# A four-layer decoder kernel: joint statistics in one attention, three stages laid out anew, split loads and stores

## What was changed

In L1_xattn, where both a first and a second normalisation fall in a step, VectorE does both statistics interleaved at the head of its step with one `negmean` for both, GpSimd does one add, one power and one product on two columns, `kblock` is built before `v`, and ScalarE writes `held` by a second scale and shift. L1_ffn becomes five stages deep: ScalarE normalises and scales, GpSimd rounds, buffers are doubled. L2_ffn's first pass keeps norm and scores; its shared MLP moves into the search, which takes two bits a step by three counts (16 steps). `x` is loaded with one semaphore for its first eighth and one for the rest, awaited on VectorE at tile 8, at the start and after both routed stages; the relative table is prepared in the first block. The last MoE stage stores each quad of the output as it is done. The relative-bias block and the closing store block are gone.

```diff
+        both = c.paired(it)
+        if both:
+            after(pool, c, "mv_done", it, 0)
+            nc.gpsimd.tensor_tensor(k.vareps[:, par, :], k.moments[:, par, :, 1], k.eps[:, 0:1].broadcast_to([P, 2]),
+                                    ALU.add).then_inc(start.did["var_done"], 1)
+            after(pool, c, "var_done", it, 0)
+            nc.gpsimd.tensor_tensor(k.rstd[:, par, :], k.vareps[:, par, :], k.half_power[:, 0:1].broadcast_to([P, 2]),
+                                    ALU.pow).then_inc(start.did["rstd_done"], 1)
+            after(pool, c, "rstd_done", it, 0)
+            nc.gpsimd.tensor_tensor(k.nmr[:, par, :], k.negmean[:, par, :], k.rstd[:, par, :],
+                                    ALU.mult).then_inc(start.did["nmr_done"], 1)
...
+            masks = k.key_scale[:, keys.a, :].rearrange("p (h o) -> p h o", o=1).broadcast_to([P, GH, P])
+            nc.gpsimd.tensor_tensor(k.kblock[:, b2, :, :], kT, masks, ALU.mult).then_inc(keys.did["kblock_done"], 1)
         if guarded is not None:
-            if start is None:
-                after(pool, c, "v_raw", it, 3)
+            after(pool, c, "v_raw", it, 3)
+            pool_pause(k, pool, guarded.did["guard_pause"], 6, guarded.tile)
...
-                else:
-                    nc.gpsimd.tensor_copy(kept, k.xn[:, b1, :]).then_inc(norm.did["held_done"], 1)
...
+            if start.name == "L1_xattn":
+                nc.scalar.activation(k.held[:, start.columns()], k.x[:, start.columns()], ACT.Identity,
+                                     scale=k.rstd[:, par, 0:1], bias=k.nmr[:, par, 0:1]).then_inc(start.did["held_done"], 1)
...
+        after(dve, c, "z_loaded", it, back, each=16)
+        nc.vector.tensor_tensor(post, k.z[:, par, :], k.held[:, part.columns()], ALU.add).then_inc(part.did["post_sum"], 1)
+        after(dve, c, "nmr_done", it, 3)
+        nc.vector.bn_stats(k.stats[:, par, :], k.x[:, start.columns()]).then_inc(start.did["mv_part"], 1)
+        after(dve, c, "post_sum", it, back)
+        nc.vector.memset(k.pause[:, 1:2], 0.0)
+        nc.vector.bn_stats(k.post_stats[:, par, :], post).then_inc(part.did["post_mv_part"], 1)
+        after(dve, c, "mv_part", it, 0)
+        nc.vector.memset(k.pause[:, 0:1], 0.0)
+        nc.vector.bn_aggr(k.meanvar[:, par, :], k.stats[:, par, :]).then_inc(start.did["mean_done"], 1)
+        after(dve, c, "post_mv_part", it, back)
+        nc.vector.memset(k.pause[:, 2:3], 0.0)
+        nc.vector.bn_aggr(k.post_meanvar[:, par, :], k.post_stats[:, par, :]).then_inc(part.did["post_mean_done"], 1)
+        after(dve, c, "mean_done", it, 0)
+        after(dve, c, "post_mean_done", it, back)
+        nc.vector.tensor_scalar(k.negmean[:, par, :], k.moments[:, par, :, 0], -1.0, None,
+                                ALU.mult).then_inc(start.did["mv_done"], 1)
...
@@ bitlinear_pass @@
+                    t, b = it - 3, 1 - par
...
+                    pool_pause(k, pool, k.b_pause_h, 5, t)
+                    for q in range(4):
+                        nc.gpsimd.tensor_scalar(k.b_hq[:, b, q, :], k.b_h[:, b, q, :], MAGIC, QMAX, ALU.subtract,
+                                                ALU.min).then_inc(k.b_hq_done, 1)
...
+                    pool_pause(k, pool, k.b_pause_x, 6, t)
+                    nc.gpsimd.tensor_scalar(k.b_xq[:, b, :], k.b_xn[:, b, :], MAGIC, QMAX, ALU.subtract,
+                                            ALU.min).then_inc(k.b_xq_done, 1)
...
-                    dve.wait_ge(k.b_hchain, after)
-                    for q in range(4):
-
-                        if positive(4 * t + q - 3):
-                            dve.wait_ge(k.b_hT_psum, 4 * t + q - 3)
-                        nc.vector.tensor_scalar(k.b_hq[:, q, :], k.b_h[:, q, :], MAGIC, QMAX, ALU.subtract,
-                                                ALU.min).then_inc(k.b_hq_done, 1)
...
-                    quad_norm(k, dve, m, k.x, it, par, xn)
...
-                    for q in range(4):
-                        nc.vector.tensor_scalar(xn[:, q * P:(q + 1) * P], xn[:, q * P:(q + 1) * P], k.b_xinv[:, q:q + 1],
-                                                MAGIC, ALU.mult, ALU.add).then_inc(k.b_qchain, 1)
...
-                    nc.vector.tensor_scalar(k.b_xq[:, par, :], xn, MAGIC, QMAX, ALU.subtract,
-                                            ALU.min).then_inc(k.b_xq_done, 4)
...
-                    t = it - 2
+                        xn = k.b_xn[:, b, q * P:(q + 1) * P]
+                        nc.scalar.activation(xn, xn, ACT.Identity, scale=k.b_xinv[:, q:q + 1],
+                                             bias=k.magic[:, 0:1]).then_inc(k.b_xr_done, 1)
...
+                    for q in range(4):
+                        nc.scalar.activation(k.b_xn[:, par, q * P:(q + 1) * P], k.x[:, bass.ds((4 * it + q) * P, P)],
+                                             ACT.Identity, scale=k.q_rstd[:, par, q:q + 1],
+                                             bias=k.q_nmr[:, par, q:q + 1]).then_inc(k.f_xn, 1)
...
@@ dense_moe_pass @@
+                if active(it, 2, ends):
+                    t = it - 2
+                    sp.wait_ge(k.m_res, t + 1)
+                    sp.dma_start(k.d["out"][bass.ds(t * QW, QW), :].rearrange("(q p) c -> p q c", p=P),
+                                 k.x[:, bass.ds(t * QW, QW)].rearrange("p (q c) -> p q c", q=4)).then_inc(k.stored, 16)
...
@@ score_pass @@
-def shared_pass(k, ps, m, r):
+def score_pass(k, ps, m, r):
...
+                    quad_moments(k, dve, m, k.x, it, par)
...
+                if active(it, 1, ends):
+                    t, b = it - 1, 1 - par
+                    pe.wait_ge(k.f_xT, front + 4 * t + 4)
+                    if positive(t - 1):
+                        pe.wait_ge(k.r_scoreT, t - 1)
+                    nc.tensor.matmul(ps[0:E, 2 + b, :], k.router[r.name][:, :], k.held[:, bass.ds(t * QW, QW)], start=True,
+                                     stop=True).then_inc(k.r_logitT, 1)
...
+                    nc.scalar.activation(scoreT[:, b, :], ps[0:E, 2 + b, :], ACT.Sigmoid).then_inc(k.r_scoreT, 1)
...
+                        act.wait_ge(k.f_xT_psum, front + 4 * it - 4)
+                    nc.scalar.activation(k.pause_act[:, 0:1], k.eps[:, 0:1], ACT.Copy)
+                    for q in range(4):
+                        nc.scalar.activation(k.q_xn[:, par, q * P:(q + 1) * P], k.x[:, bass.ds((4 * it + q) * P, P)],
+                                             ACT.Identity, scale=k.q_rstd[:, par, q:q + 1],
+                                             bias=k.q_nmr[:, par, q:q + 1]).then_inc(k.f_xn, 1)
...
+                    nc.scalar.activation(k.held[:, bass.ds(it * QW, QW)], ps[:, 6 + par, :], ACT.Copy).then_inc(k.f_xT, 4)
...
@@ choose_tokens @@
-            with dve.Fori(0, 30) as bit:
-
-                count = Count(bit, 4)
-                nc.vector.tensor_tensor(cand.bitcast(I32), thr.bitcast(I32), k.bits[:, bass.ds(bit, 1)],
-                                        ALU.bitwise_or).then_inc(k.c_chain, 1)
...
-                nc.vector.tensor_scalar(work, score, cand, None, ALU.is_ge, ALU.add, accum_out=k.c_count[:, 0:1]).then_inc(k.c_chain, 1)
-                dve.wait_ge(k.c_chain, count.next())
-                dve.wait_ge(k.c_psum, bit + 1)
...
-                nc.vector.tensor_scalar(cand, ps[:, 0, 0:1], cap, cand, ALU.is_ge, ALU.mult).then_inc(k.c_chain, 1)
...
-                nc.vector.tensor_tensor(thr, thr, cand, ALU.max).then_inc(k.c_chain, 1)
...
+            def step(it, par, ends):
+                if active(it, 0, ends):
+
+                    count = Count(it, CC)
+                    nc.vector.tensor_tensor(cand.bitcast(I32), thr.bitcast(I32).broadcast_to([P, 3]),
+                                            k.bits[:, bass.ds(3 * it, 3)], ALU.bitwise_or).then_inc(k.c_chain, 1)
+                    dve.wait_ge(k.c_chain, count.next())
+                    for j in range(3):
+                        nc.vector.tensor_scalar(k.c_work[:, j, :], score, cand[:, j:j + 1], None, ALU.is_ge, ALU.add,
+                                                accum_out=k.c_count[:, j:j + 1]).then_inc(k.c_chain, 1)
+                        counted = count.next()
+                    dve.wait_ge(k.c_chain, counted)
+                if active(it, 1, ends):
+                    t, b = it - 1, 1 - par
+                    dve.wait_ge(k.sig_ready, t + 1)
+                    dve.wait_ge(k.up_ready, t + 1)
+                    nc.vector.tensor_tensor(hidden[b], hidden[b], ps[:, 3:3 + FC, :], ALU.mult).then_inc(k.hidden_ready, 1)
+                if active(it, 2, ends):
+                    t = it - 2
+                    dve.wait_ge(k.down_ready, t + 1)
+                    xt = k.x[:, bass.ds(t * QW, QW)]
+                    nc.vector.tensor_tensor(xt, xt, ps[:, 5, :], ALU.add).then_inc(k.res_ready, 1)
+                if active(it, 0, ends):
+                    dve.wait_ge(k.c_psum, it + 1)
+
```

(123 more changed lines are left out.)

548 lines of the change are left out of this document (221 added, 327 removed).

## The computation

```python
x = x + L0_attn(ln(x));  x = x + L0_xattn(ln(x), ctx, ctx);  x = x + L0_ffn(ln(x))    # routed experts, top 8 of 64
x = x + L1_attn(ln(x))
x = x + L1_xattn(ctx, ln(x))   # attention, then a layernorm with gamma and beta on its result (second normalisation)
x = x + L1_ffn(ln(x))          # ternary weights, activations rounded to 8 bits: gate, up, silu, down
x = x + L2_attn(ln(x));  x = x + L2_xattn(ln(x), ctx)
x = x + L2_ffn(ln(x))          # 16 experts, each takes its 1024 best tokens, plus a shared gated MLP
x = x + L3_attn(ln(x));  x = x + L3_xattn(ln(x), ctx, ctx, mask);  x = x + L3_ffn(ln(x))   # small dense MoE

def bitlinear(x, w):           # per row: scale to 127, round, clip; w is -1, 0, 1 times one scale
    return einsum('bsi,oi->bso', act_quant(x), weight_quant(w))

scores = sigmoid(h @ gate_w.T); topk_score, topk_ids = top_k(scores.T, cap)   # L2_ffn: cap = 1024 of 8192
shared = (silu(x @ sh_gate.T) * (x @ sh_up.T)) @ sh_down.T                    # 128 -> 256 -> 128
```

## Where the time went without the edit

| part of the span | us | what is in it |
|---|---|---|
| the whole profiled execution | 5424.38 (span 5422.6) | PE 77% busy, DVE 57%, ACT 37%, POOL 42% |
| start to first attention statistics | 0 to 38.46 | loads to 24.91, four LoRA products, relative table 30.84 to 38 |
| L1_xattn | 1837 to 2310 | 64 tiles |
| L1_ffn | 2337 to 2600 | 16 quads, 3 stages deep |
| L2_ffn scores and shared MLP | 3336 to 3480 | 16 quads |
| L2_ffn search | 3484 to 3571.7 | 30 bits |
| last add to the end of the output store | 5404.48 to 5422.6 | eight pieces issued from 5405.91 |

### One profiled run, no edit

The page is one execution under the profiler, slowest core; times in us unless marked ns, Lnnn a source line. Parts: engine busy times, 40 slices in busy tenths (PEclk is TensorE's granted clock), DMA queues, the critical chain, the costliest instruction groups (busy, mean ns, idle before and its releaser), DMA issues. The chain is left out here.

```text
span 5422.6 us, 287237 instructions
## 1 busy us (share of the span) xinstructions
PE 4196.6 (77%) x120935; PEld 3342.5 (62%) x120944; DVE 3092.1 (57%) x11142; ACT 1999.3 (37%) x5449; POOL 2280.5 (42%) x4326
## 2 busy tenths in 40 slices
PE   6999977253999877734899898618885998889987
PEld 5877764132666666612677786414554887778866
DVE  3555558432444677789555555574333656776656
ACT  3554446010434333323444453102222553335622
POOL 3443422275333566600233442006884446664510
PEclk9999988555999876666899998859997999999989
DMA  3000002433000111100000001203442000000001
GB/s 85 5 6 18 17 21 58 76 62 73 2 0 0 25 30 29 28 8 0 2 0 4 19 19 28 54 13 75 74 74 43 0 2 19 17 12 1 0 2 31
DMA packets 379912, 139.86 MB, mean 26 GB/s; under 512 B 216118, under 2 KB 372870, under 8 KB 379430
## 3 DMA queue, kind: packets, MB, share of 16 engines
q1 hardware_dynamic: 344822, 107.59, 8.5%
q0 software_dynamic: 34816, 28.34, 3.8%
HBM read 91.45 MB, written 43.85 MB: 25 GB/s over the span
## 5 line engine op out<-in xcount | busy, mean ns | idle before, releaser
L980 DVE TENSOR_REDUCE rowmax<-ps 128x16 f32<-128x1024 f32 x512 | 627.0, 1225 | 758.0 <-PE ps L639 758.0
L658 PE MATMUL ps<-qT,kblock 32*64 32x64 f32 x36864 | 972.5, 233 | 44.2 <-issue 38.1
L658 PEld LDWEIGHTS ps<-qT,kblock 32*64 32x64 f32 x36864 | 803.3, 138 | 94.3 <-issue 45.8
L639 PE MATMUL ps<-kblock,qT 32*64 32x128 f32 x16384 | 811.0, 298 | 9.8 <-issue 9.5
L521 POOL TENSOR_TENSOR vareps<-meanvar,eps 128x1 f32<-128x1 f32 x576 | 133.1, 231 | 1595.1 <-DVE negmean L954 1595.1
L682 PE MATMUL ps<-v,probT 64*64 64x64 f32 x36864 | 794.0, 233 | 2.4 <-ACT probT L858 1.1
L858 ACT ACTIVATE probT<-ps 128x1024 f32<-128x1024 f32 x512 | 523.7, 1023 | 700.8 <-PE ps L669 700.6
L682 PEld LDWEIGHTS ps<-v,probT 64*64 64x64 f32 x36864 | 710.8, 146 | 102.3 <-issue 99.4
L558 POOL TENSOR_TENSOR kblock<-kT,key_scale 128x512 f32<-128x512 f32 x576 | 599.9, 1042 | 39.0 <-ACT kT L840 27.1
L639 PEld LDWEIGHTS ps<-kblock,qT 32*64 32x64 f32 x16384 | 485.1, 139 | 145.7 <-issue 119.9
L844 ACT ACTIVATE xn<-x_res,nmr,rstd 128x128 f32 (+1 forms) x512 | 252.9, 494 | 501.7 <-POOL nmr L528 501.2
(11 more groups left out here) (353 smaller groups left out, 9297.0 us busy)
## 6 DMA issues: line engine op xcount, KB each, us to landing
ctxT<-in_ctxT SPq DMA_DIRECT2D x256, 64.0 KB, 1.9
held<-in_g_w SPq DMA_DIRECT2D x16, 836.0 KB, 4.8
ctxT<-in_ctxT SPq DMA_DIRECT2D x256, 32.0 KB, 1.9
table<-prob SPq DMA_DIRECT2D x32, 256.0 KB, 2.4
x_dram<-x_res SPq DMA_DIRECT2D x32, 256.0 KB, 2.4
x_res<-x_dram SPq DMA_DIRECT2D x16, 512.0 KB, 7.2
x_res<-in_x SPq DMA_DIRECT2D x8, 512.0 KB, 7.1
x_res<-in_e_w SPq DMA_DIRECT2D x64, 64.0 KB, 1.8
```

Source lines behind the costliest of these rows:

```text
L639: mm = nc.tensor.matmul(k.s1[S * b:S * b + S, g % 2, at:at + 2 * S].rearrange("p (h s) -> p h s", h=2), k.qT[rows, buf, S * b:S * b + S], ...
L658: mm = nc.tensor.matmul(out, k.kblock[rows, buf, h, S * b:S * b + S], k.qT[rows, buf, S * b:S * b + S], start=not part.softmax or (first a ...
L980: nc.vector.tensor_reduce(spread, heads, AX.X, ALU.max).then_inc(soft.did["max_raw"], 1)
```

## On the chip

New time over old: 0.9686, so faster.

The changed kernel takes 5235.44 us (median of 4 runs, 5229.31 to 5238.03) against 5405.56 us for the kernel before in the same comparison (4 runs): a ratio of 0.9686, 95% interval 0.9673 to 0.97. That is 170 us less; 5215 had been forecast, between 5130 and 5300.

What follows compares the result with a forecast made beforehand. Each changed stage was taken to have its own bound, so gains add: 21 + 28 + 14 + 55 + 54 + 30 = 202, giving 5203 us. With some lost to new waits, 5215 was said, 8 in 10 between 5130 and 5300.

Steps and rivals of the forecast that it cites:

- the guarded attention: L1_xattn: taking v, the second normalisation's work and a power off the path to kblock saves 1 us on most tiles, 55.
- the reloads: After each of two routed stages, awaiting only the first eighth of the reloaded x gains 14 us, twice.
- the start: Kernel start: awaiting the first eighth and preparing the table beside the loads brings first statistics from 38.46 to about 17, gain 21.
- the 12 us that the forecast took off its sum for new waits: Whole kernel: some gain would be lost to new waits, so 5215 us was said where the terms gave 5203.
- The ternary stage: L1_ffn, bound by VectorE: shedding 4.6 us of 16.5 per quad gives 74, less 20 for two more pipeline stages: 54.
- The search stage: L2_ffn, 144 plus 97 us: scores-only pass about 85, search with MLP 125 at about 7.5 us a step; gain about 30.
- scores alone should take about 85: L2_ffn's first pass, 144 us before: left with scores alone, it takes about 85 us.
- one eighth should take 3 to 4: Reload after each routed stage: issue to first statistics falls from 18 us to 3 to 4 when one eighth is awaited.
- The final store: End of the kernel: the output store is hidden except for its last quad, gaining 14 us.
- The other side of the forecast: Joint head's wait for reloaded z adds 1.5 us to 64 tiles; GpSimd roundings, half clock lose the rest: 5430 us; slower 0.03.

## Afterwards

### Why the prediction was right in sum, and where its steps missed

The time came out at 5235 us where 5215 was forecast. One gain was nearly twice as large as argued and another stage gave nothing: the guarded attention gave 44 us more than its term and the stage with the expert search 46 less. That these two cancelled was luck. The rest of the shortfall is the reloads and the start, 22 us less than their terms, of which the 12 us that the forecast took off its sum for new waits cover a part. The main cause of the measured gain is the guarded attention, L1_xattn, which took 99 of the 186 us between the two profiled executions: with that attention put back as it was and all else changed, the kernel took 5342.85 us, a ratio of 0.9872 to the kernel before instead of 0.9686.

- **The guarded attention, forecast 55 us, measured 99.** The forecast said that no engine is full, that a step (one tile for each position of the pipeline) is a loop through VectorE, GpSimd and TensorE, and that taking work out of the path before `kblock` ends TensorE's wait for it. The wait, 51.2 us in 350, was gone afterwards. The size was off: the step fell by 1.58 us, from 7.70 to 6.12, where 1 us on most tiles was forecast. With only the order on GpSimd undone (`v` again built before `kblock`), the step was 6.69 us, so the order is worth 36 us; with only the joint statistics undone it was 6.86, so they are worth 46; with only the kept copy back on GpSimd 6.27, worth 10 by the trace and nothing that the total shows. Together 92 of the 96 by which the whole attention undone lengthens these steps.
- **The wait for `kblock` was only a part of the path.** It came back (47.6 us in 240) with the whole attention undone, and with neither main part alone. With the order undone TensorE waited instead for the running maximum on VectorE, 46.4 us in 240 where the changed kernel has 27.8; with the joint statistics undone it waited 45.9 us for ScalarE's exponential, and ScalarE 98.6 for the scale and shift where the changed kernel has 68.7. So either part removes the wait that the forecast named, and each still costs time by another one. The joint part was argued to save a power as well; it does not, as a power of two columns takes 1114 ns and one of a single column 549. What it saves would then be place in the step, the first normalisation's scale and shift no longer behind the other work; this is read from the waits, and no run moved the place alone.
- **The clock was left out of that term.** The granted clock of TensorE, a mix of its two levels of 1.2 and 2.4 GHz, rose from 0.71 to 0.91 in the stretch as the waits ahead of it shrank. TensorE's busy time in a step fell from 301.58 / (390 / 7.70) = 5.95 us to 194.00 / (240 / 6.12) = 4.95 with about the same instructions (198 and 204 products). How much of the 1.58 us is that and how much the shorter hand-offs was not separated in this stage. The Trainium skill, "TensorE: Matmul & The Clock Gate", section "What's actually happening", states that the half clock is the default and that activity lifts it. By that rule, the traces agree: in 240 us, 0.74 and 6257 products with the old attention, 0.84 and 7272 or 6963 with either main part undone, 0.91 and 7988 with all of the change.
- **The ternary stage, forecast 54 us, measured 52, with two misses that cancel.** VectorE was to shed 4.6 us of a 16.5 us quad and two more pipeline stages were to cost 20. VectorE's busy time over the stage fell from 241.75 to 188.02 us, 3.4 a quad: what stayed on it got slower, a 128x512 scaling from 482 to 551 ns and a 128x4 maximum with a constant from 170 to 325, and why was not looked into. The quads follow each other at 12.4 us ((2402.0 - 2215.9) / 15) where they followed at 16.4 ((2587.1 - 2341.1) / 15), 60 us over 15 of them, so that filling and draining the deeper pipeline took back some 8. The stage is no longer bound by VectorE alone: GpSimd is busy 189.67 of 221 us, as a rounding of 128x512 takes it 1919 ns, where VectorE took 421. No run altered this stage; this is from the two traces.
- **The search stage, forecast 30 us faster, measured 16 slower.** The step that failed is "scores alone should take about 85", for which the forecast showed no working: the first pass took 143.1 us, hardly less than the 148.0 it had taken with the shared MLP. No engine there is full: VectorE is busy 23 us, TensorE 76, ScalarE 50. The pass is a chain, 8.1 us a quad on the mean, of copy, statistics, power, normalisation, transposes and score transposes, in which each engine waits for the last, and TensorE, now idle half of it, fell from a clock of 0.93 to 0.50. With VectorE's statistics put ahead of the copy the pass took 126.5 us at the same clock; with TensorE's wait filled by unused products its clock was 0.85 and the pass took 127.1. Each is worth some 16 us of the pass by itself; whether they add, and what else keeps the pass from 85, is open. The search itself came near its forecast: 16 steps at 6.5 us ((3391.5 - 3294.3) / 15) against 7.5, but it replaced 30 steps at 2.98 us, so that with the shared MLP inside it is 20.6 us longer than before, where 28 was forecast.
- **The reloads, forecast 28 us, measured 11.** The step that failed is "one eighth should take 3 to 4": first statistics stand 12.8 us behind the second reload's first issue. The wait is for the first eighth, but the queue issues all eight in the same block before it gets to that wait, and this takes 11.07 us. This is read from the timeline; no kernel that issues the rest later was run, and as the quickest of the kernel's loads of this size took 4.0 us from issue to landing, 3 to 4 was low even without that. The Trainium skill, "DMA: Bandwidth & Descriptors", section "Issuing engines are not separate DMA queues", calls the time to initiate a transfer usually small relative to the transfer. Here eight issues took 11.12 of the 17.9 us of the reload in the kernel before, and the measurement decides; whether a part of it is waiting for the transfers ahead was not looked into.
- **The start, forecast 21, measured 17.** First statistics were forecast at about 17 us and stood at 21.9. Here the issue of the eight loads takes 15.55 us, from 4.03 to 19.58, and the wait for the first stands behind it in the same way.
- **The final store, forecast 14, measured 14.2:** the store behind the last add shrank from 17.4 to 3.2 us.
- **The other side of the forecast** was that the joint head would wait for the stored and reloaded rows, 1.5 us in each step, and that GpSimd's wide roundings with TensorE at half clock would give back the rest. The profile puts 1.2 us in 240 on that load; another 12.5 us of idle before the same addition, 0.3 us a step, it puts on nothing that it shows. In the ternary stage the clock was 0.58 (0.66 before) and the stage still gained 52 us; in the search it was 0.95. The half clock cost time in the first pass of L2_ffn, which this rival did not name.

### What to carry to other kernels

Estimate a pipelined pass by its loop and not by the work of its busiest engine: follow one step in the timeline from an instruction to its next occurrence, and see whether each engine's program order puts a wait for the end of the chain ahead of the work that starts it. Taking work out of a pass can leave it nearly as long as it was, at half the clock: here TensorE's busy time fell from 128 to 76 us and the pass from 148 to 143. A wait for the first piece of a split load gains little while the issue of all pieces stands ahead of it: 5 us of the 14 forecast. That issuing the rest later would give the remainder is not shown.

### What the runs showed of the hardware

A GpSimd power of one column takes 549 ns, of two 1114, of four in the quad stages about 1010, so that merging two columns gained nothing over two calls and merging four would have gained half (an estimate from these three); what makes the step between one and two was not looked into. Adding three unused 512-column products per quad to a pass made the whole pass 16 us shorter, and its clock rose from 0.50 to 0.85. Beside a busy GpSimd the same 128x512 scaling on VectorE took 551 ns instead of 482; the cause was not looked into. Eight loads of 512 KB took the queue 11.07 us to issue, between 0.4 and 1.8 us each, and at the start 15.55 us.
